# Modulation rows by transfer instead of by matmul, two layers in a new order of turns

## The chip, the cores and the metric

One core of a Trainium2 chip runs the whole program. The metric is the device time of one execution in microseconds; the median of three runs of the kernel before is 341.72 us (341.13 to 343.35).

## The reference, cut to what matters

Sixteen batches of 128 tokens and 144 features go through two transformer layers with the same conditioning vector per batch. Layer 0 has a causal attention and a SiLU MLP, layer 1 a full attention and a tanh-GELU MLP; both have 16 heads of 9 features and 576 hidden features.

```
mod = silu(c) @ Wa + ba                                    # per batch: 6 rows of 144
sh1, sc1, g1, sh2, sc2, g2 = split(mod, 6)
x = x + g1 * attention(layernorm(x) * (1 + sc1) + sh1)
x = x + g2 * mlp(layernorm(x) * (1 + sc2) + sh2)
```

## The kernel before, in words

Tokens lie on the 128 partitions. Work is cut into 16 **turns**: a turn takes two batches (a pair) through one layer. Turn t belongs to **stream** t % 4 and is the stream's turn number n = t // 4. Each of the four streams has its own SBUF tiles and its own PSUM tile `ps` of two banks, one per batch, which every product of the stream goes through. A stream takes its first pair through layer 0 (n = 0) and layer 1 (n = 1), then its second pair (n = 2, 3): `layer = n % 2`.

A turn is a chain over the engines. With the lines of the kernel:

- first norm: DVE takes statistics (L515, L519); POOL makes the root (L296, L298); TensorE spreads shift, scale and gate of each batch to 128 partitions with a matmul of a selector against the modulation rows in fp16, high and low part stacked (`modulation`, L657); ACT copies the gate to SBUF (`gates`, L392); DVE scales and shifts, with scale and shift read from PSUM (L525, L533); the result is split into fp16 high (DVE, L539) and low parts (DVE, L541, and POOL, L303 and L305);
- attention: transposes (L666 to L668), QKV (L682), again transposes (L691), scores twice, once for the row maxima (L710, DVE L579, negated and scaled by DVE in L584) and once transposed for the exponential (L734, ACT L422); in layer 0 POOL cuts the exponentials to the causal half (L326); then the products with V (L747) and the projection (L772);
- DVE multiplies by the gate (L554, into the tile `ln`), POOL adds to x (L309);
- second norm, built as the first, then the MLP (L790, ACT L443, L801), gate and addition.

The modulation rows of a layer come from `ada`: two halves for the two norms, each four f32 matmuls (L628) into the PSUM tile of stream 3, a copy by ACT (L356), and three steps of DVE (L469 adds 1 to the scale, L471 and L473 make the fp16 parts). Both layers' halves are made in the start-up.

What order the work has is written out by hand: `ORDER` holds for each engine a string with one character per step (a yield of the generator), the turn in hex or x for a start-up step. An engine takes its steps strictly in that order and waits on semaphores inside them. SyncE has no such string: it issues all loads in program order, waits for the layer-0 weights to be used up before it loads layer 1's into the same tiles (L255), and stores the results.

Of the kernel before, what the change touches and what calls it, by code (L numbers as in the profile page):

```python
# [5 lines left out]
F32 = mybir.dt.float32  # L6
F16 = mybir.dt.float16
# [42 lines left out]
MREP = 64  # L50
# [8 lines left out]
    "POOL": ("x0011021233000021301011011104422122513452320332533326637647447555488599686697776a9a979498ab8b889"  # L59
             "99b888a9adaa8dbcbc3babacdab6bb5aeebfcafeccf79ece2ed8ddffbfedecdxff"),  # L60
    "ACT": ("xxx012001xx01x12x30x000302100310021101x110113010021242111243242235223435233325233224345343163344"
            "604455744654565575442557657446565585668967667689679768977777676697a77799a9898a9b8a898899b8489b58"
            "896ba98899889aaadbaba3abdcbaadcbacbbcaadbbaacbccbxccbccbebcecfe8cfdbfecfcccdededcededefeea7fedef"
            "feddfffedeffeefddfddffdffe"),
    "DVE": ("x0xx0012011201x02010101030132131x3x12002x03020021102312112130134434x31435x4225524245224233x45434"
            "33352356565635654747746446464567656576575575478788579768699686966969189897797979772678aa8a78a8ba"
            "9baba9a90b898a959b8a898b8ba8bb39bdbdd8cadaccacaadcacbacbcccbcbdbbabdeddcceeb6dfefcfcdfeccef9ecbe"
            "feefecffffeededeeededffddfdaf7fff4defefdc8"),
    "PE": ("x021xx00x1010x010102130012010301300100200102013121110121101213002012x314231231143242213252232240"
           "354325343323423234234354234534563353456744544564454456576555464556765546576474567557865576986766"  # L70
           "76638667969578679698779677977797689697a7778798a9898a89b99a8a899b8a9988a889ba8889ba9b998b88b8a9ab"
           "daba8baacbadaab2daacbac8bbcbbacbacd4caacbbcbcacdbcbcdbecdcccbbdccefce7dcffedcefececfcecedefdef6d"
           "efddedfeefebeefeedfeddfdffedfeffcefefdfeddfadff9defffd"),
# [7 lines left out]
def first_row(turn):  # L81
    s, n = turn % STREAMS, turn // STREAMS
    return 2 * (s + STREAMS * (n // 2))
# [37 lines left out]
def two_layer_kernel(nc, x, c_rep, w_main, w_edge, w_proj, w_fc2, w_ada, edge_mask, batch_sel, out):  # L121
    ctx = ExitStack()
    with ctx:
# [19 lines left out]
        sel = sb("sel", [MREP, B], F16)  # L143
        selc = sb("selc", [MREP, B], F32)
# [5 lines left out]
        raw_main = sb("raw_main", [MAIN, COLS], F32)  # L150
        raw_edge = sb("raw_edge", [MAIN, COLS], F32)
# [5 lines left out]
        wa_sb = [sb(f"wa_sb{l}", [HROWS, 2, MOD], F32) for l in range(2)]  # L157
        mod_f = sb("mod_f", [MREP, MOD], F32)
        mod_b = [sb(f"mod_b{l}", [MREP, MOD], F16) for l in range(2)]

        gate = each("gate", [128, 2, D], F32)
        ln = each("ln", [128, 2, D], F32)
        stats = each("stats", [128, 2, 6], F32)
# [9 lines left out]
        probs = each("probs", [128, 2, NJ, NG, 128], F32)  # L173
        rden = each("rden", [128, 2, H], F32)
# [20 lines left out]
        const_in, sel_in, c_in = sem("const_in"), sem("sel_in"), sem("c_in")  # L195
# [5 lines left out]
        sel_ok, silu_ok, fill_ok = sem("sel_ok"), sem("silu_ok"), sem("fill_ok")  # L201
# [3 lines left out]
        ada_one, ada_hi, mod_ok = sem("ada_one"), sem("ada_hi"), sem("mod_ok")  # L205

        mod_ps, gate_sb = streams(sem, "mod_ps"), streams(sem, "gate_sb")
# [17 lines left out]
        def _(sp):  # L225
            def raw(l, p):
# [8 lines left out]
            def rows(n, r0, r1):  # L235
                sp.dma_start(x_all[:, r0:r1, :], x[r0:r1, :, :].rearrange("b t d -> t b d")).then_inc(x_in[n], 16)

            sp.dma_start(c_sb[:, :, :], c_rep).then_inc(c_in, 16)
            ada(0, 0)
            sp.dma_start(selc[:, :], batch_sel).then_inc(sel_in, 16)  # L240
            sp.dma_start(edge_sb[:, :], edge_mask).then_inc(const_in, 16)
            rows(0, 0, 2)
            raw(0, 0)
            rows(1, 2, 8)
            ada(0, 1)
            ada(1, 0)
            ada(1, 1)
            raw(0, 1)
            sp.dma_start(wp_sb[0][:, :, :], w_proj[0]).then_inc(wp_in[0], 16)
            sp.dma_start(w2_sb[0][:, :, :], w_fc2[0]).then_inc(wp_in[0], 16)  # L250
            rows(2, 8, B)
            sp.dma_start(wp_sb[1][:, :, :], w_proj[1]).then_inc(wp_in[1], 16)
            sp.dma_start(w2_sb[1][:, :, :], w_fc2[1]).then_inc(wp_in[1], 16)
            for p in range(2):
                sp.wait_ge(w_ok[0][p], 2)  # L255
                raw(1, p)

            for t in range(TURNS):
                s, n = t % STREAMS, t // STREAMS
                if n % 2 == 1:  # L260
                    r0 = first_row(t)
                    sp.wait_ge(x_ok[s], at(n, 2, 2))
                    sp.dma_start(out[r0:r0 + 2, :, :].rearrange("b t d -> t b d"),
                                 x_all[:, r0:r0 + 2, :]).then_inc(y_stored, 16)
            sp.wait_ge(y_stored, 16 * PAIRS)

        @block.gpsimd
        def _(pool):
            def startup():
                nc.gpsimd.memset(ident[:, :], 0.0).then_inc(zeroed, 1)  # L270
                nc.gpsimd.memset(causal[:, :, :], 0.0).then_inc(zeroed, 1)
                nc.gpsimd.memset(minus_half[:, :], -0.5).then_inc(zeroed, 1)
                nc.gpsimd.memset(eps_sb[:, :], EPS).then_inc(zeroed, 1)
                pool.wait_ge(zeroed, 4)
                nc.gpsimd.affine_select(out=ident[:, :], in_=ident[:, :], compare_op=ALU.not_equal, fill=1.0,
                                        base=0, pattern=[[-1, 128]], channel_multiplier=1).then_inc(ident_ok, 1)
                nc.gpsimd.affine_select(out=causal[:, :, :], in_=causal[:, :, :], compare_op=ALU.is_ge, fill=-1e30,
                                        base=0, pattern=[[0, NG], [-1, 128]],
                                        channel_multiplier=1).then_inc(ident_ok, 1)
# [3 lines left out]
                pool.wait_ge(fill_ok, 2 * STREAMS)  # L283
                for s in range(STREAMS):
# [3 lines left out]
                yield  # L288

            def turn(t):  # L290
                s, n = t % STREAMS, t // STREAMS
                layer, r0 = n % 2, first_row(t)

                def root(k):
# [3 lines left out]
                    nc.gpsimd.tensor_tensor(rstd[s][:, :], veps[s][:, :], minus_half[:, :], ALU.pow).then_inc(rstd_ok[s], 1)  # L298

# [7 lines left out]
                def residual(k):  # L307
                    pool.wait_ge(gated_ok[s], at(n, 2, k + 1))
                    nc.gpsimd.tensor_tensor(x_all[:, r0:r0 + 2, :], x_all[:, r0:r0 + 2, :], ln[s][:, :, :],  # L309
                                            ALU.add).then_inc(x_ok[s], 1)  # L310

                root(0)
                yield
# [5 lines left out]
                                      qk_cat[s][:, :, H:2 * H, 0:HD]).then_inc(qk_dup[s], 1)  # L319
                yield  # L320
# [12 lines left out]
                yield  # L333
                again(1)
# [7 lines left out]
        def _(act):  # L342
            def startup():
# [3 lines left out]
                act.wait_ge(ident_ok, 2)  # L347
# [3 lines left out]

                def ada(l, p):
                    act.wait_ge(ada_ps, 2 * l + p + 1)
                    wait(act, mod_ok, 2 * l + p - 1)
                    cols = slice(p * MOD // 2, (p + 1) * MOD // 2)
                    nc.scalar.copy(mod_f[:, cols], ps[STREAMS - 1][0:MREP, p, 0:MOD // 2]).then_inc(ada_sb, 1)  # L356
# [15 lines left out]
                ada(1, 0)  # L372
                yield
                ada(1, 1)
                yield
# [9 lines left out]
            def turn(t):  # L385
                s, n = t % STREAMS, t // STREAMS
                layer = n % 2

                def gates(k):
                    act.wait_ge(mod_ps[s], at(n, 2, k + 1))  # L390
                    wait(act, gated_ok[s], at(n, 2, k))
                    nc.scalar.copy(gate[s][:, :, :], ps[s][:, :, 2 * D:3 * D]).then_inc(gate_sb[s], 1)  # L392
# [6 lines left out]
                gates(0)  # L399
                yield  # L400
                h_rows(H_ATT)
                yield
                act.wait_ge(qkv_ps[s], at(n, 2, 2))
                for i in range(2):
# [14 lines left out]
                for u in range(HALVES):  # L419
                    b, j0 = u // 2, 2 * (u % 2)  # L420
                    act.wait_ge(st_ps[s], at(n, HALVES, u + 1))
                    nc.scalar.activation(probs[s][:, b, j0:j0 + 2, :, :].rearrange("p j g q -> p (j g q)"),  # L422
# [12 lines left out]
                gates(1)  # L435
                yield
# [16 lines left out]
        def _(dve):  # L453
            def startup():
# [5 lines left out]
                dve.wait_ge(sel_in, 16)  # L460
                nc.vector.tensor_copy(sel[:, :], selc[:, :]).then_inc(sel_ok, 1)
                yield

                def ada(l, p):
                    k = 2 * l + p
                    cols = slice(p * MOD // 2, (p + 1) * MOD // 2)
                    f, m = mod_f[:, cols], mod_b[l][:, cols]
                    dve.wait_ge(ada_sb, k + 1)
# [34 lines left out]
            def turn(t):  # L503
# [3 lines left out]
                def stats_of(k):  # L507
                    if k == 1:
                        dve.wait_ge(x_ok[s], at(n, 2, 1))
                    else:  # L510
                        wait(dve, x_ok[s], at(n, 2, 0))
                        if layer == 0:
                            dve.wait_ge(x_in[2 if n else min(s, 1)], 16)
# [368 lines left out]
```

## Time and profile before

| what | value |
|---|---|
| median of the runs | 341.72 us |
| profiled execution | 341.45 us, its span 339.7 us |
| TensorE busy | 307.5 us, 91% of the span |
| DVE busy | 252.3 us, 74% |
| ACT busy | 211.2 us, 62% |
| POOL busy | 131.4 us, 39% |
| granted TensorE clock, mean | 0.974 |
| data moved by DMA | 6.82 MB |

Busy is the time in which at least one instruction of the engine runs. Matmuls are pipelined and overlap, so group totals of TensorE add up to more than its busy time. The time of an execution is the span from the first to the last instruction and 1.75 us around it.

### The profile page before, as it was taken

How to read it: one execution, taken by the hardware profiler on the slowest of the kernel's cores; microseconds unless marked ns; L12 is line 12 of the kernel's file. 1: busy time of each engine (PE TensorE's matmuls, PEld its weight loads, DVE VectorE, ACT ScalarE, POOL GpSimd, SP SyncE). 2: the span in 40 equal slices, each digit the busy share in tenths (PEclk: the TensorE clock that was granted, in tenths of full speed). 3: DMA queues.
4: the chain of work that ended last, by engine and by line, in shares of the span. 5: the costliest groups of instructions: out<-in, count | busy, mean ns of one | idle time of the engine just before them, and what ended most of it. 6: DMA issues, size and time to landing. Idle time of an engine off the chain costs nothing.

```text
span 339.7 us, 9208 instructions
## 1 busy us (share of the span) xinstructions
PE 307.5 (91%) x3775; PEld 214.6 (63%) x3792; DVE 252.3 (74%) x642; ACT 211.2 (62%) x359; POOL 131.4 (39%) x254
## 2 busy tenths in 40 slices
PE   3798888999999998999999988998999998889995
PEld 0244356766667776777567755667667675666785
DVE  3758988879888977986767847976688789834731
ACT  2333667659768967596735784566776737867540
POOL 8121166335773224232502484406751234002322
PEclk9999779799999999999999999999999999959999
DMA  5940002000000000000000000000000000000001
GB/s 166 240 128 4 0 2 62 3 2 0 3 2 2 2 2 3 0 19 20 2 2 2 18 19 3 2 2 2 1 2 3 2 2 1 2 2 4 17 2 52
DMA packets 6817, 6.82 MB, mean 20 GB/s; under 512 B 648, under 2 KB 6072, under 8 KB 6776
## 3 DMA queue, kind: packets, MB, share of 16 engines
q1 hardware_dynamic: 6776, 6.24, 7.0%
q8 instruction: 30, 0.49, 0.6%
q14 instruction: 11, 0.09, 0.1%
HBM read 5.06 MB, written 1.18 MB: 18 GB/s over the span
## 4 chain that ended last, share of the span: by engine, by line
PE 71%; DVE 14%; ACT 6%; issue 4%; POOL 3%; DMA 1%; POOLq 0%; SPq 0%; DVEq 0%
PE ps L801 10%; PE ps L790 10%; PE ps L747 9%; PE ps L682 7%; PE ps L772 5%; DVE mx L579 5%; PE ps L710 5%; PE ps L734 4%; PE ps L657 4%; PE ps L705 4%; PE ps L628 3%; ACT probs L422 3%; PE ps L755 2%; PE ps L719 2%; PE ps L763 2%
## 5 line engine op out<-in xcount | busy, mean ns | idle before, releaser
L579 DVE TENSOR_REDUCE mx<-ps 128x8 f32<-128x1024 f32 x64 | 77.8, 1220 | 15.5 <-PE ps L710 15.1
L422 ACT ACTIVATE probs<-ps 128x1024 f32<-128x1024 f32 x64 | 65.1, 1029 | 15.6 <-PE ps L734 15.0
L309 POOL TENSOR_TENSOR x_all<-x_all,ln 128x288 f32<-128x288 f32 x32 | 25.3, 792 | 76.5 <-DVE ln L554 76.2
L326 POOL TENSOR_SCALAR_AFFINE_SELECT probs<-probs 128x1024 f32<-128x1024 f32 x32 | 35.8, 1126 | 19.5 <-ACT probs L422 19.5
L790 PE MATMUL ps<-hT,w 112*128 112x256 f16 (+1 forms) x320 | 42.3, 274 | 0.6 <-DVE hT L547 0.4
L801 PE MATMUL ps<-w_sb,probs 128*128 128x144 f32 x256 | 38.1, 291 | 0.0
L747 PE MATMUL ps<-probs,v_aug 128*20 128x128 f32 x1024 | 34.8, 287 | 0.9 <-ACT probs L422 0.5
L303 POOL TENSOR_TENSOR h_cat<-ln,h_cat 128x64 f16<-128x64 f32 x32 | 15.7, 490 | 50.5 <-DVE h_cat L539 50.5
L790 PEld LDWEIGHTS ps<-hT,w 112*128 112x128 f16 (+1 forms) x320 | 29.0, 99 | 8.9 <-issue 2.9
L801 PEld LDWEIGHTS ps<-w_sb,probs 128*128 128x128 f32 x256 | 33.3, 189 | 2.0 <-issue 1.0
L747 PEld LDWEIGHTS ps<-probs,v_aug 128*20 128x20 f32 x1024 | 27.7, 105 | 6.6 <-issue 2.2
L682 PE MATMUL ps<-w,hT 112*128 112x432 f16 (+1 forms) x128 | 30.7, 388 | 1.2 <-ACT hT L397 0.8
L734 PE MATMUL ps<-qkT 28*128 28x128 f16 x512 | 25.8, 220 | 5.0 <-ACT probs L422 3.1
L710 PEld LDWEIGHTS ps<-qkT 27*128 27x128 f16 x512 | 14.9, 94 | 19.8 <-issue 15.6
L710 PE MATMUL ps<-qkT 27*128 27x128 f16 x512 | 25.9, 220 | 1.5 <-DVE mx L579 0.8
L554 DVE TENSOR_TENSOR ln<-ps,gate 128x288 f32<-128x288 f32 x32 | 14.4, 454 | 17.2 <-PE ps L801 10.9
L397 ACT COPY hT<-ps 112x384 f16<-112x384 f16 x32 | 15.3, 480 | 18.7 <-PE ps L668 17.9
L428 ACT COPY qkT<-ps 128x256 f32<-128x256 f32 x32 | 11.9, 373 | 23.2 <-PE ps L747 23.1
L734 PEld LDWEIGHTS ps<-qkT 28*128 28x128 f16 x512 | 14.7, 93 | 17.1 <-ACT probs L422 7.8
L443 ACT ACTIVATE probs<-ps 128x512 f32<-128x512 f32 x32 | 18.8, 597 | 8.4 <-PE ps L790 8.2
L298 POOL TENSOR_TENSOR rstd<-veps,minus_half 128x2 f32<-128x2 f32 x32 | 22.4, 701 | 2.5
L657 PE MATMUL ps<-mod_b,sel 64*128 64x432 f16 x64 | 17.7, 365 | 4.7 <-DVE ln L554 2.5
(81 smaller groups left out, 595.4 us busy)
## 6 DMA issues: line engine op xcount, KB each, us to landing
out_dram<-x_all SPq DMA_DIRECT2D x8, 144.0 KB, 1.9
wa_sb<-w_ada_dram SPq DMA_DIRECT2D x4, 270.0 KB, 7.0
w_sb<-w_fc_dram SPq DMA_DIRECT2D x2, 360.0 KB, 8.8
x_all<-x_dram SPq DMA_DIRECT2D x1, 576.0 KB, 10.2
raw_main<-w_main_dram SPq DMA_DIRECT2D x2, 252.0 KB, 5.2
raw_edge<-w_edge_dram SPq DMA_DIRECT2D x2, 252.0 KB, 5.7
x_all<-x_dram SPq DMA_DIRECT2D x1, 432.0 KB, 5.9
raw_main<-w_main_dram SPq DMA_DIRECT2D x2, 189.0 KB, 5.4
```

What stands on the lines that cost most here:

```text
L298: nc.gpsimd.tensor_tensor(rstd[s][:, :], veps[s][:, :], minus_half[:, :], ALU.pow).then_inc(rstd_ok[s], 1)
L309: nc.gpsimd.tensor_tensor(x_all[:, r0:r0 + 2, :], x_all[:, r0:r0 + 2, :], ln[s][:, :, :], ALU.add).then_inc(x_ok[s], 1)
L326: nc.gpsimd.affine_select(out=p, in_=p, compare_op=ALU.is_ge, fill=0.0, base=0, pattern=[[0, 2 * NG], [1, 128]], channel_multiplier=-1).th ...
L422: nc.scalar.activation(probs[s][:, b, j0:j0 + 2, :, :].rearrange("p j g q -> p (j g q)"), ps[s][:, :, :].rearrange("p i k -> p (i k)"), AC ...
L579: nc.vector.tensor_reduce(mx[s][:, b, j0:j0 + 2, :].rearrange("p j g -> p (j g)"), ps[s][:, :, :].rearrange("p i (g k) -> p (i g) k", g=NG ...
L657: last = nc.tensor.matmul(ps[s][:, b, 0:3 * D], sel[:, r0 + b:r0 + b + 1].broadcast_to([MREP, 128]), mod_b[layer][:, 3 * k * D:3 * (k + 1) ...
L682: last = nc.tensor.matmul(ps[s][:, b, 0:3 * D], hT[s][0:rows, hc, b * T:(b + 1) * T], w16[layer][0:rows, wc, 0:3 * D], start=(i == 0), sto ...
L710: last = nc.tensor.matmul(ps[s][:, i, g * 128:(g + 1) * 128], qkT[s][r:r + PARTS, b, g, :], qkT[s][r:r + PARTS, b, NG + g, :], start=(laye ...
L734: last = nc.tensor.matmul(ps[s][:, i, g * 128:(g + 1) * 128], qkT[s][r:r + MROW + 1, b, NG + g, :], qkT[s][r:r + MROW + 1, b, g, :], start ...
L747: last = nc.tensor.matmul(ps[s][SLOT * j:SLOT * j + 2 * VROW, b, a * 128:(a + 1) * 128], v_aug[s][:, b, i, NJ * a + j, :], probs[s][:, b, ...
L790: last = nc.tensor.matmul(ps[s][0:n_out, k % 2, (m % 2) * TOK:(m % 2 + 1) * TOK], w16[layer][0:rows, wc, w0:w0 + n_out], hT[s][0:rows, hc, :],
L801: last = nc.tensor.matmul(ps[s][:, b, 0:D], ff_rows(s, m, 1)[0:rows, b * T:(b + 1) * T], w2_sb[layer][0:rows, m, :], start=(m == 0), stop= ...
```

## The change

- The selector, the fp16 modulation rows, `modulation` on TensorE, `gates` on ACT and the tiles `gate` and `mod_b` go. The f32 rows stay in `mod_f`, one tile per layer, batch b on partition b.
- SyncE sends, for each norm k of a turn, four transfers from SBUF to SBUF: per batch shift and scale (288 floats) and then the gate (144 floats) of one partition of `mod_f`, each to all 128 partitions of the stream's tile `rows`. It waits for `mod_ok`, for the last reader of the old shift and scale (`norm_ok`), and for that of the old gate (`gated_ok`). SyncE has an `ORDER` string now; so its waits stand in a written order among the loads and stores.
- DVE reads shift, scale and gate from `rows`; the gated product goes to a tile of its own, `gated_x`.
- A stream takes both its pairs through layer 0 (n = 0, 1) and then both through layer 1 (n = 2, 3): `layer = n // 2`. The first statistics of turn n wait for the residual of turn n - 2 in layer 1, and in layer 0 for the input alone; the orders place a turn's first norm among the steps of the turn before it.
- The fp16 high part moves from DVE to POOL (`high`), and so does the scaling of the maxima, in one instruction a turn instead of two.
- In the start-up SyncE sends the first rows of four turns ahead of the second half of layer 0's Wa and of the MLP weights. Layer 1's weights come after layer 0's, and layer 1's Wa last, into the tile of the raw weights; its two `ada` halves are made at the start of turn 7. POOL's fills are cut into one step per stream.
- All five order strings are new.

```diff
-MREP = 64
+MREP = B
...
-    return 2 * (s + STREAMS * (n // 2))
+    return 2 * (s + STREAMS * (n % 2))
...
+            def mod_row(l, r, c0, n):
+                return mod_f[l][r:r + 1, c0:c0 + n].unsqueeze(1).broadcast_to([1, 128, n])
...
+                stacked(0, 0)
+                yield
+                batches(1, 2, 8)
+                yield
+                ada(0, 1)
+                yield
+                stacked(0, 1)
+                yield
...
+            def turn(t):
...
+                layer, r0 = n // 2, first_row(t)
+                for k in range(2):
+
+                    sp.wait_ge(mod_ok, 2 * layer + k + 1)
+                    wait(sp, norm_ok[s], norm(n, k - 1, NORMED) if k else norm(n - 1, 1, NORMED))
+                    for b in range(2):
+                        sp.dma_start(rows[s][:, b, 0:2 * D], mod_row(layer, r0 + b, 3 * k * D, 2 * D)).then_inc(rows_in[s], 16)
+                    yield
+                    wait(sp, gated_ok[s], at(n, 2, k))
+                    for b in range(2):
+                        sp.dma_start(rows[s][:, b, 2 * D:3 * D], mod_row(layer, r0 + b, (3 * k + 2) * D, D)).then_inc(gate_in[s], 16)
+                    yield
...
+                def high(k):
+                    pool.wait_ge(norm_ok[s], norm(n, k, NORMED))
+                    wait(pool, turned_ps[s], turned(n, H_ATT, 1) if k else turned(n - 1, H_MLP, 1))
+                    wait(pool, edge_ok[s], at(n, 4, 2 * k))
+                    nc.gpsimd.tensor_copy(h_cat[s][:, :, HI_EDGE:LO_MAIN], ln[s][:, :, :]).then_inc(norm_ok[s], 1)
...
+                pool.wait_ge(mx_ok[s], at(n, HALVES, HALVES))
+                nc.gpsimd.tensor_scalar(qk_cat[s][:, :, 0:H, MROW].rearrange("p b (g j) -> p b g j", g=NG),
...
-                        wait(dve, x_ok[s], at(n, 2, 0))
-                        if layer == 0:
+                        if layer == 1:
+
+                            dve.wait_ge(x_ok[s], at(n - 1, 2, 0))
...
-                    dve.wait_ge(gate_sb[s], at(n, 2, k + 1))
+                    wait(dve, edge_ok[s], at(n, 4, 2 * k))
+                    dve.wait_ge(rows_in[s], 32 * at(n, 2, k + 1))
...
-                                                       scalar=mv[s][:, b, 0:1], in1=ps[s][:, b, D:2 * D],
+                                                       scalar=mv[s][:, b, 0:1], in1=rows[s][:, b, D:2 * D],
...
-                    nc.vector.tensor_tensor(ln[s][:, :, :], ps[s][:, :, 0:D], gate[s][:, :, :],
+                    wait(dve, x_ok[s], at(n, 2, k))
+                    dve.wait_ge(gate_in[s], 32 * at(n, 2, k + 1))
+                    nc.vector.tensor_tensor(gated_x[s][:, :, :], ps[s][:, :, 0:D], rows[s][:, :, 2 * D:3 * D],
...
-                modulation(0)
-                yield
+                if t == 2 * STREAMS - 1:
+                    pe.wait_ge(gated_ok[s], at(n, 2, 0))
+                    for p in range(2):
+                        ada(1, p)
+                    yield
```

## Rows read from the trace of the kernel before

**Rows 1.** Stretches of the span: busy us (instructions) per engine, granted clock, DMA.

```profile
30.00:332.00 302.00, 280.63 (x3661) 201.94 (x3678) 233.21 (x579) 200.94 (x336) 116.77 (x205) 0.97 0.02 6
332.00:339.70 7.70, 4.05 (x31) 3.49 (x30) 1.28 (x3) 0.38 (x1) 2.33 (x3) 0.98 0.19 57
10.00:20.00 10.00, 9.66 (x25) 3.38 (x26) 6.95 (x25) 2.02 (x7) 2.27 (x6) 1.00 1.07 262
```

**Rows 2.** The page's chain that ended last, by engine and by line.

```profile
PE 71%; DVE 14%; ACT 6%; issue 4%; POOL 3%; DMA 1%; POOLq 0%; SPq 0%; DVEq 0%
PE ps L801 10%; PE ps L790 10%; PE ps L747 9%; PE ps L682 7%; PE ps L772 5%; DVE mx L579 5%; PE ps L710 5%; PE ps L734 4%; PE ps L657 4%; PE ps L705 4%; PE ps L628 3%; ACT probs L422 3%; PE ps L755 2%; PE ps L719 2%; PE ps L763 2%
```

**Rows 3.** Stretches again, of the modulation matmuls (L657) alone.

```profile
0.00:15.20 15.20, 2.34 (x6) 0.70 (x6) 1.00 0.80 192
...
30.00:332.00 302.00, 15.41 (x58) 3.35 (x58) 0.97 0.02 6
```

**Rows 4.** What TensorE waited for: us in total, times, longest.

```profile
PE ps L734 <- ACT probs L422: 3.1, 7, 0.6
PE ps L657 <- DVE ln L554: 2.5, 5, 0.8
PE ps L705 <- DVE mx L579: 2.2, 5, 0.8
...
PE ps L666 <- POOL h_cat L305: 1.3, 4, 0.5
```

**Rows 5.** Timeline of the start-up: start, length in us, what [idle before].

```profile
3.71 0.46 SPq L228 DMA_DIRECT2D raw_main<-w_main_dram  x1
...
4.89 3.11 PE L628 MATMUL ps<-wa_sb,sc_sb 73*64 73x432 f32 x4 [4.89 <-DMA wa_sb<-w_ada_dram]
...
8.04 0.51 ACT L356 COPY mod_f<-ps 64x432 f32<-64x432 f32 x1 [4.79 <-PE ps L628]
...
8.59 0.23 DVE L469 TENSOR_SCALAR mod_f<-mod_f 64x144 f32<-64x144 f32 x1 [2.02 <-ACT mod_f L356]
...
15.25 0.36 PE L666 MATMUL ps<-ident,h_cat 128*112 128x128 f16 x1
...
19.45 3.14 PE L628 MATMUL ps<-wa_sb,sc_sb 73*64 73x432 f32 x4
...
27.45 1.67 PE L628 MATMUL ps<-wa_sb,sc_sb 73*64 73x432 f32 x4
```

**Rows 6.** Transfers by line: queue, count, KB each, median us to landing.

```profile
out_dram<-x_all SPq DMA_DIRECT2D x8, 144.0 KB, 1.9
```

**Rows 7.** Groups by line: busy us, mean ns | idle before, releasers.

```profile
L326 POOL TENSOR_SCALAR_AFFINE_SELECT probs<-probs 128x1024 f32<-128x1024 f32 x32 | 35.8, 1126 | 19.5 <-ACT probs L422 19.5
...
L525 DVE SCALAR_TENSOR_TENSOR ln<-x_all,mv,ps 128x144 f32<-128x144 f32 x64 | 20.3, 359 | 1.3 <-ACT gate L392 0.8
...
L303 POOL TENSOR_TENSOR h_cat<-ln,h_cat 128x64 f16<-128x64 f32 x32 | 15.7, 490 | 50.5 <-DVE h_cat L539 50.5
...
L541 DVE TENSOR_TENSOR h_cat<-ln,h_cat 128x224 f16<-128x224 f32 x32 | 14.1, 441 | 1.1
...
L392 ACT COPY gate<-ps 128x288 f32<-128x288 f32 x32 | 12.7, 399 | 8.8 <-PE ps L657 8.5
...
L539 DVE CAST h_cat<-ln 128x288 f16<-128x288 f32 x32 | 11.8, 370 | 1.1
...
L317 POOL COPY qk_cat<-qk_cat 128x288 f16<-128x288 f16 x16 | 8.9, 554 | 19.8 <-ACT qk_cat L408 19.8
...
L305 POOL COPY h_cat<-h_cat 128x64 f16<-128x64 f16 x32 | 7.8, 243 | 0.0
...
L584 DVE TENSOR_SCALAR qk_cat<-mx 128x16 f16<-128x16 f32 x32 | 7.3, 228 | 1.1
```

**Rows 8.** DVE's low part and POOL's subtraction beside it: ns min/median/max.

```profile
L541 DVE TENSOR_TENSOR h_cat<-ln,h_cat x32: 391/393/1165, 12.9 to 326.3; 128x224 f16<-128x224 f32 x32
...
L303 POOL TENSOR_TENSOR h_cat<-ln,h_cat x32: 303/512/517, 13.0 to 326.4; 128x64 f16<-128x64 f32 x32
```

More of the change, by code:

```diff
@@ L65 @@
[L65 to L73, printed above, removed]
+    "SP": ("xxx1032xxx031xxx15022314260445xx35769578746a98876b9aabcb98cd3aebc4f8d6ae7dfcd01effe5e92dxcbd8bfc"
+           "fae9"),
@@ L156, in two_layer_kernel @@
         w2_sb = [sb(f"w2_sb{l}", [128, FCH, D], F32) for l in range(2)]
[L157 to L161, printed above, removed]
+        mod_f = [sb(f"mod_f{l}", [MREP, MOD], F32) for l in range(2)]
+        rows = each("rows", [128, 2, 3 * D], F32)
         ln = each("ln", [128, 2, D], F32)
+        gated_x = each("gated_x", [128, 2, D], F32)
         stats = each("stats", [128, 2, 6], F32)
@@ L233, in ada, with batches @@
                 sp.dma_start(wa_sb[l][:, :, cols], w_ada[l][:, :, cols]).then_inc(wa_in[l][p], 16)
-            def rows(n, r0, r1):
+            def batches(n, r0, r1):
                 sp.dma_start(x_all[:, r0:r1, :], x[r0:r1, :, :].rearrange("b t d -> t b d")).then_inc(x_in[n], 16)
[L238 to L241, printed above, removed]
@@ L264, in _ @@
                                  x_all[:, r0:r0 + 2, :]).then_inc(y_stored, 16)
+                    yield
+            run(ORDER.get("SP", ""), startup(), turn)
             sp.wait_ge(y_stored, 16 * PAIRS)
@@ L282, in startup @@
                     nc.gpsimd.memset(v_aug[s][:, :, :, :, :], 0.0).then_inc(fill_ok, 1)
-                pool.wait_ge(fill_ok, 2 * STREAMS)
-                for s in range(STREAMS):
+                    if s == 0:
+                        nc.gpsimd.memset(causal[:, :, :], 0.0).then_inc(zeroed, 1)
+                        pool.wait_ge(zeroed, 4)
+                        nc.gpsimd.affine_select(out=causal[:, :, :], in_=causal[:, :, :], compare_op=ALU.is_ge,
+                                                fill=-1e30, base=0, pattern=[[0, NG], [-1, 128]],
+                                                channel_multiplier=1).then_inc(ident_ok, 1)
+                    pool.wait_ge(fill_ok, 5 * s + 2)
                     for i in range(2):
@@ L333, in turn @@
                 yield
+                high(1)
+                yield
                 again(1)
@@ L342, in _, with ada @@
         def _(act):
+            def ada(l, p):
+                act.wait_ge(ada_ps, 2 * l + p + 1)
+                cols = slice(p * MOD // 2, (p + 1) * MOD // 2)
+                nc.scalar.copy(mod_f[l][:, cols], ps[STREAMS - 1][0:MREP, p, 0:MOD // 2]).then_inc(ada_sb, 1)
             def startup():
@@ L386, in turn @@
                 s, n = t % STREAMS, t // STREAMS
[L387 to L392, printed above, removed]
+                layer = n // 2
                 def h_rows(what):
@@ L397, in h_rows @@
                     nc.scalar.copy(hT[s][:, :, 0:T], src).then_inc(turned_sb[s][0], 1)
-                gates(0)
-                yield
+                if t == 2 * STREAMS - 1:
+                    for p in range(2):
+                        ada(1, p)
+                    yield
                 h_rows(H_ATT)
@@ L510, in stats_of @@
                     else:
-                        wait(dve, x_ok[s], at(n, 2, 0))
-                        if layer == 0:
+                        if layer == 1:
+                            dve.wait_ge(x_ok[s], at(n - 1, 2, 0))
+                        else:
                             dve.wait_ge(x_in[2 if n else min(s, 1)], 16)
+                    wait(dve, norm_ok[s], norm(n, k, 0))
                     for b in range(2):
@@ L562, in turn @@
                 yield
+                low(0)
+                yield
+                if t == 2 * STREAMS - 1:
+                    for p in range(2):
+                        ada(1, p)
+                    yield
                 h_rows(H_ATT)
@@ L610, in turn @@
                 yield
+                low(1)
+                yield
                 h_rows(H_MLP)
@@ L619, in _, with ada @@
         def _(pe):
-            def startup():
-                def ada(l, p):
-                    k = 2 * l + p
-                    pe.wait_ge(wa_in[l][p], 16)
-                    wait(pe, ada_sb, k - 1)
-                    cols = slice(p * MOD // 2, (p + 1) * MOD // 2)
-                    rows = HALF + 1
-                    for c in range(2):
-                        last = nc.tensor.matmul(ps[STREAMS - 1][0:MREP, p, 0:MOD // 2], sc_sb[:, c, :],
-                                                wa_sb[l][0:rows, c, cols], start=(c == 0), stop=(c == 1))
-                    last.then_inc(ada_ps, 1)
+            def ada(l, p):
+                k = 2 * l + p
+                pe.wait_ge(wa_in[l][p], 16)
+                wait(pe, ada_sb, k - 1)
+                cols = slice(p * MOD // 2, (p + 1) * MOD // 2)
+                rows = HALF + 1
+                for c in range(2):
+                    last = nc.tensor.matmul(ps[STREAMS - 1][0:MREP, p, 0:MOD // 2], sc_sb[:, c, :],
+                                            wa_sb[l][0:rows, c, cols], start=(c == 0), stop=(c == 1))
+                last.then_inc(ada_ps, 1)
+            def startup():
                 pe.wait_ge(silu_ok, 1)
@@ L648, in turn, with turn_h @@
                 s, n = t % STREAMS, t // STREAMS
-                layer, r0 = n % 2, first_row(t)
-                def modulation(k):
-                    pe.wait_ge(mod_ok, 2 * layer + k + 1)
-                    if n == 0 and k == 0 and s == STREAMS - 1:
-                        pe.wait_ge(ada_sb, 4)
-                    wait(pe, gated_ok[s], at(n, 2, k))
-                    for b in range(2):
-                        last = nc.tensor.matmul(ps[s][:, b, 0:3 * D], sel[:, r0 + b:r0 + b + 1].broadcast_to([MREP, 128]),
-                                                mod_b[layer][:, 3 * k * D:3 * (k + 1) * D], start=True, stop=True)
-                    last.then_inc(mod_ps[s], 1)
-                def turn_h(k):
+                layer, r0 = n // 2, first_row(t)
+                def turn_h(k):
+                    wait(pe, gated_ok[s], at(n, 2, k))
                     pe.wait_ge(edge_ok[s], at(n, 4, 2 * k + 2))
                     pe.wait_ge(norm_ok[s], norm(n, k, LO))
+                    if n == 0 and k == 0:
+                        pe.wait_ge(consts_ok, 2)
+                        pe.wait_ge(ones_ok, 1 + 3 * STREAMS)
+                    if t % STREAMS == STREAMS - 1 and n < 2 and k == 0:
+                        pe.wait_ge(ada_sb, 2 * (n + 1))
                     for b in range(2):
@@ L672, in turn @@
                 terms = ((0, 0, MAIN), (0, 1, MAIN), (1, 0, MAIN), (2, 2, 3 * EDGE))
-                modulation(0)
-                yield
+                if t == 2 * STREAMS - 1:
+                    pe.wait_ge(gated_ok[s], at(n, 2, 0))
+                    for p in range(2):
+                        ada(1, p)
+                    yield
                 turn_h(0)
@@ L774, in turn @@
                     last.then_inc(pj_ps[s], 1)
-                yield
-                modulation(1)
                 yield
@@ L856, in _layout @@
     c_rep = np.zeros((HROWS, 2, MREP), c.dtype)
-    for p in range(2):
-        c_rep[:HALF, :, 32 * p:32 * p + B] = c.T.reshape(2, HALF, B).transpose(1, 0, 2)
+    c_rep[:HALF] = c.T.reshape(2, HALF, B).transpose(1, 0, 2)
     a["c_rep"] = c_rep
```

169 lines of the change are left out of this document (76 added, 93 removed).

## Prediction

> **What bounds the kernel now.** The whole span comes first [rows 1]: from 30 to 332 us TensorE is busy 280.6 of 302 us, DVE 233.2, ACT 200.9, POOL 116.8. Before that stretch it is a start-up, behind it a drain of 7.7 us. The chain that ended last [rows 2] says the same: 71% of it lies on TensorE, 14% on DVE, 6% on ACT, 3% on POOL. So what TensorE no longer issues is worth nearly its own length between 30 and 332 us, and what leaves DVE or ACT is worth only what it did to TensorE's 302 - 280.6 = 21.4 us of gaps. The modulation matmuls (L657) are 3.7% of that chain, 12.6 us of 339.7.
>
> The profiled execution took 341.45 us around a span of 339.7; the median of the runs shown is 341.72, 0.27 above. I work against 341.45.
>
> **The change, part by part.**
>
> **Modulation matmuls go.** Sixteen turns have two norms of two matmuls each: 64 instructions. Between 30 and 332 us 58 of them hold TensorE for 15.41 us, the other six for 2.34 us in the start-up [rows 3]. The chain holds at least 12.6 - 2.3 = 10.3 us of the 58. I take 15.4, because TensorE is the fullest engine in that stretch; 10.3 is the low end. Ahead of them stand waits of 2.5 us for DVE's gating product, and ahead of the h transposes 1.3 us for POOL [rows 4]; the first has lost its instruction, and the second belongs to norms that now finish earlier in half the cases. I take 3.8 together, from 2 to 4.
>
> **The first norm under the MLP.** Today the next turn's first modulation needs the PSUM tile that the MLP's result still fills, its gate overwrites the old gate, and, every second turn, its input is that very result. After the change it needs none of the three, so statistics, scaling and splitting of turn n+1 run while the MLP of turn n is on TensorE. That takes one of two norms per turn out of the stream's own chain, but three other streams fill TensorE meanwhile, so most of it is hidden already. What it may return is part of the 17.6 us of gaps left (21.4 - 3.8): nothing to all. I take 2 us, for the largest named waits left are the softmax's, 3.1 and 2.2 us [rows 4].
>
> **Start-up** [rows 5]. The first Wa matmuls end at 8.0 us; ACT's copy ends at 8.6, DVE's +1 takes 0.23, so the first rows can be sent at 8.9. Two issues and a landing of 1.9 us [rows 6] give 11.6; two scalings of 0.36 us for each of two batches [rows 7] 13.0; POOL's new high part 0.5, then DVE's low part 0.4 beside POOL's copies 0.7: transposes at 14.3 where they now begin at 15.25. That is 1 us. Of the four Wa products, the two of layer 1 leave the start-up (3.1 us at 19.45, 1.7 us at 27.45), and the second of layer 0 moves from ahead of the first transposes to behind the first QKV product (3.1 us). Together: -1.0 - 4.8 + 3.1 = -2.7 us. The same two products return before turn 7, at the fast rate of the last one: 2 x 1.67 = +3.3 us. SyncE sends layer 0's second Wa half and the MLP weights behind four waits for the first rows; a whole attention lies ahead of their first use, and it issued a transfer in 0.46 us, so I cost that at nothing; if they were late, the first second norm or the first MLP product would wait.
>
> **Other engines.** ACT loses 32 gate copies of 399 ns (12.7 us). DVE loses 32 casts of 370 ns and 32 scalings of 228 ns (19.1 us); the two scaling passes (359 ns) read the rows from SBUF instead of PSUM. POOL gains the casts and 16 scalings of the maxima: by its copy of the same 288 elements (554 ns) 17.7 us, plus about 0.3 x 16 = 5 us, on 116.8 of 302. Each lies beside TensorE's work and costs nothing in the sum. The cover is the other three streams; without it a high part waits up to one causal cut of 1126 ns on POOL's queue [rows 7].
>
> A rule speaks against the SBUF operands. First the rows: DVE's low part, which has two SBUF inputs, takes 391 ns at least and once 1165, 0.77 more; POOL's subtraction beside it has 303 at least and 512 in the middle [rows 8]. By its mean of 441 [rows 7], DVE lost 50 ns on each. With 128 such scalings that is 6.4 us of DVE's slack, and the sum stays. The Trainium skill, "SBUF — State Buffer", section "Who interferes with whom", says that a DVE instruction with two SBUF inputs and a GpSimd instruction that reads SBUF exclude each other for a whole instruction. The trace agrees with that for the one long case; were it so in each of 128, for 512 ns each, DVE would gain 66 us and stand at 280 of 302, level with TensorE.
>
> **The row transfers** are the unknown. Each turn sends, per norm and batch, 288 floats and then 144 floats of one partition to 128: 147,456 and 73,728 bytes. There are 64 of each, together 14.2 MB, from 9 us to about 300 us: 49 GB/s are needed. Low end of the price: the one SBUF-to-elsewhere transfer of the trace, the output, moves 144 KB in 1.9 us [rows 6], and in the start-up the sixteen DMA engines moved 262 GB/s [rows 1]; by these everything is hidden, rows being sent an attention or an MLP ahead of use. High end: sixteen engines read one partition, and if that gives one engine's share, 262/16 = 16.4 GB/s, a pair of row transfers takes 18 us, a pair of gates 9, and all of them 865 us. No row shows one partition read 128 times. I take the low end, because the output row is nearest in source, size and packet, and keep the other for the range.
>
> **Sum:** -15.4 - 3.8 - 2.0 - 2.7 + 3.3 = -20.6: 341.45 - 20.6 = 320.9, against the median the same: **321 us**. This case's own range is 305 (all 21.4 us of gaps given back) to 336 (10.3 us for the matmuls, no gap given back, the start-up's and turn 7's +0.6, and 4 us more of waiting on POOL).
>
> **Rivals.** *One partition feeds sixteen DMA engines too slowly* (slower than before). Place: the wait for the rows ahead of each scaling. Neighbouring turns' rows lie in partitions two apart, and if two of them are served side by side at 16.4 GB/s each, 14.2 MB take 432 us; with 11 us ahead of the first and 16 us of MLP and drain behind the last that is 459 us; served singly, near 890. It decides from below 49 GB/s, and then TensorE idles in every turn. For it: there are 128 reads of one line; against it: nothing but the output row. The Trainium skill, "SBUF — State Buffer", section "Door 1: The DMA port swizzle", gives four partitions one port with 27.6 GB/s measured; by that the transfers would take 513 us one at a time, an estimate from that page. No run here shows it yet.
>
> *POOL's queue takes the wait's place.* Two more stops (high part, scaled maxima) per norm and turn behind cuts of 1.13 us: 32 + 16 stops, a third of them late by 1.2 us, would put 19 us into TensorE's gaps: 340 us, no change. Against it: POOL stays at 46% of the stretch.
>
> *The first norm was hidden anyway*, and gaps stay: -10.3 - 2.7 + 3.3 - 2 = 330 us. It lies inside the forecast's own range and shares its chance.
>
> **How the numbers follow.** Forecast with that last rival 0.50; slow rows 0.42 (of this, a tenth or so of the whole only mildly late, 345 to 380); POOL's queue 0.08. The range from 305 to 480 holds the first and last cases and the slow rows with two partitions side by side, and leaves out 0.2: rows served singly, and a little below 305. The likeliest case's own range is 305 to 336. One per cent (3.4 us) is about what a measurement tells from no change: faster 0.50, within it 0.07, slower 0.43.
>
> **What would show it.** Right: no modulation matmuls, TensorE's busy time near 290 us, rows landing in 2 to 4 us, idle time ahead of the scalings near none, first transposes near 14 us. Wrong: rows landing in 8 us or more, DVE's scalings idle behind DMA, DMA's share of the span high at few GB/s, a TensorE share far under 80% and a lower granted clock (that is the slow-row rival); or the transposes of h or of the maxima waiting for POOL by over 10 us in all.

## The result, and the profile after

The changed kernel takes 549.0 us (543.1 to 549.8, four runs) where the kernel before takes 341.5: a ratio of 1.603, 95% interval 1.592 to 1.615. The profiled execution took 549.77 us around a span of 548.1. In all that follows a median is that of all runs of a kernel, and a ratio leaves out runs over 1.5% longer than the kernel's fastest one.

The page of the changed kernel: busy time by engine, the DMA queue (packets, MB, share of sixteen engines), the chain that ended last.

```profile
PE 327.4 (60%) x3728; PEld 234.4 (43%) x3728; DVE 228.4 (42%) x569; ACT 200.3 (37%) x326; POOL 149.2 (27%) x302
...
q1 hardware_dynamic: 25128, 20.37, 62.5%
...
SPq 34%; DMA 29%; PE 20%; DVE 10%; POOL 3%; issue 3%; ACT 1%; POOLq 0%; DVEq 0%
DMA rows<-mod_f 26%; SPq L290 17%; SPq L286 16%; DVE mx L624 4%; DMA probs<-w_ada_dram 3%; PE ps L714 3%; PE ps L782 2%; PE ps L807 2%; PE ps L740 2%; PE ps L745 2%; PE ps L669 1%; PE ps L834 1%; PE ps L823 1%; DVE ln L572 1%; DVE gated_x L593 1%
```

Set beside [rows 2], the chain has moved from TensorE (71% there, 20% here) to the row transfers and SyncE, which issues them: 59% lie on `rows<-mod_f` and on lines L290 and L286. No engine is busy for more than 60% of the span.

The same kernel in two stretches, in the columns of [rows 1]: the start, when the first rows are on their way, and what corresponds to 30 to 332 us before.

```profile
15.20:30.00 14.80, 2.48 (x10) 1.12 (x10) 2.30 (x9) 0.48 (x1) 1.91 (x5) 1.00 0.82 27
30.00:532.00 502.00, 310.95 (x3626) 223.48 (x3627) 218.51 (x526) 192.98 (x311) 135.16 (x259) 0.78 0.63 36
```

In the first line the sixteen DMA engines are 82% busy and move 27 GB/s; in the start-up of before they moved 262 GB/s [rows 1]. Nearly nothing but rows is under way then. Over the whole, 14.2 MB of rows between the first issue at 8.9 us and the last at 531 are 27 GB/s too, but there as a mean of busier and idler stretches. TensorE's granted clock is 0.78 in the second line, after 0.97 before, a mean of its two levels: from 80 to 100 us, busy for 19.0 of 20 us, it had 1.00 (2.4 GHz); from 110 to 150 us, busy for 10.4 of 40, it had 0.50 (1.2 GHz). So it is busy longer than before (310.95 us against 280.6) with 64 matmuls fewer, but it is no longer what sets the time.

The transfers by name in the changed kernel, with KB and median us to landing, as [rows 6]:

```profile
rows<-mod_f SPq DMA_DIRECT2D x64, 144.0 KB, 13.0
rows<-mod_f SPq DMA_DIRECT2D x64, 72.0 KB, 8.5
out_dram<-x_all SPq DMA_DIRECT2D x8, 144.0 KB, 2.0
```

The output still lands in 2.0 us. A row transfer of the same 144 KB, whose bytes leave a single partition, takes 13.0.

Who waits for them, in us, times and longest: DVE's part, then SyncE's own queue.

```profile
DVE ln L564 <- DMA rows<-mod_f: 150.7, 16, 19.3
DVE gated_x L593 <- DMA rows<-mod_f: 75.4, 7, 22.1
```

```profile
SPq L290 <- DVE gated_x L593: 79.8, 9, 30.4
SPq L108 <- DVE ln L572: 60.2, 6, 29.6
SPq L294 <- POOL x_all L351: 43.0, 4, 20.4
```

DVE stands 226 us behind rows, 23 times. SyncE in turn waits for DVE to release the tiles that the next rows overwrite (L290, and L108, the line of the helper `wait`), and for POOL's additions before it stores results (L294). These waits of SyncE are no sign of a second cause by themselves: the first experiment below has them as long, and is fast.

The start of the changed kernel, in the form of [rows 5]:

```profile
8.06 0.51 ACT L397 COPY mod_f<-ps 16x432 f32<-16x432 f32 x1 [5.03 <-PE ps L669]
...
8.85 30.08 SPq L286 DMA_DIRECT2D rows<-mod_f  x8
...
22.07 0.65 DVE L564 SCALAR_TENSOR_TENSOR ln<-x_all,mv,rows 128x144 f32<-128x144 f32 x2 [10.46 <-DMA rows<-mod_f]
...
24.55 0.36 PE L695 MATMUL ps<-ident,h_cat 128*112 128x128 f16 x1 [16.53 <-POOL h_cat L347]
...
32.14 0.65 DVE L564 SCALAR_TENSOR_TENSOR ln<-x_all,mv,rows 128x144 f32<-128x144 f32 x2 [7.74 <-DMA rows<-mod_f]
...
38.97 5.39 SPq L238 DMA_DIRECT2D probs<-w_ada_dram  x1
...
53.21 3.06 PE L669 MATMUL ps<-probs,sc_sb 73*16 73x432 f32 x4 [17.92 <-DMA probs<-w_ada_dram]
```

The rows are ready to leave at 8.85 us, as forecast. A pair needs 10 us from the one before it (22.07 to 32.14), against the 18 us that the prediction held as the high end, and eight issues hold SyncE for 30 us. The second half of Wa stands in the same queue, is issued at 38.97 us, and TensorE waits 17.9 us for it: the later weights, which the prediction put at nothing, are dear only because the transfers ahead of them are. In the first experiment below, with fast rows, this half is issued at 13.91 us and its products start at 18.33 us with no such wait.

### The profile page after: what moved, and what is told of

It is laid out like the page before. It is cut to its first block, busy times and chain, and to the rows that moved or that the text cites. A ratio compares the mean times of both kernels' runs of the same rounds, so it can differ in the third digit from the quotient of the medians.

```text
span 548.1 us, 9204 instructions
## 1 busy us (share of the span) xinstructions
PE 327.4 (60%) x3728; PEld 234.4 (43%) x3728; DVE 228.4 (42%) x569; ACT 200.3 (37%) x326; POOL 149.2 (27%) x302
## 2 busy tenths in 40 slices
DMA packets 25170, 20.95 MB, mean 38 GB/s; under 512 B 2696, under 2 KB 24424, under 8 KB 25128
## 3 DMA queue, kind: packets, MB, share of 16 engines
q1 hardware_dynamic: 25128, 20.37, 62.5%
## 4 chain that ended last, share of the span: by engine, by line
SPq 34%; DMA 29%; PE 20%; DVE 10%; POOL 3%; issue 3%; ACT 1%; POOLq 0%; DVEq 0%
DMA rows<-mod_f 26%; SPq L290 17%; SPq L286 16%; DVE mx L624 4%; DMA probs<-w_ada_dram 3%; PE ps L714 3%; PE ps L782 2%; PE ps L807 2%; PE ps L740 2%; PE ps L745 2%; PE ps L669 1%; PE ps L834 1%; PE ps L823 1%; DVE ln L572 1%; DVE gated_x L593 1%
## 5 line engine op out<-in xcount | busy, mean ns | idle before, releaser
L564 DVE SCALAR_TENSOR_TENSOR ln<-x_all,mv,rows 128x144 f32<-128x144 f32 x64 | 21.9, 384 | 150.9 <-DMA rows<-mod_f 150.7
L695 PE MATMUL ps<-ident,h_cat 128*112 128x128 f16 x64 | 16.7, 274 | 83.9 <-DVE gated_x L593 56.7
L340 POOL CAST h_cat<-ln 128x288 f16<-128x288 f32 x32 | 13.8, 431 | 162.2 <-DVE ln L572 162.2
L823 PE MATMUL ps<-hT,w 112*128 112x256 f16 (+1 forms) x320 | 49.8, 310 | 8.1 <-DVE hT L584 7.9
L593 DVE TENSOR_TENSOR gated_x<-ps,rows 128x288 f32<-128x288 f32 x32 | 14.3, 452 | 86.9 <-DMA rows<-mod_f 75.4
L438 ACT COPY hT<-ps 112x384 f16<-112x384 f16 x32 | 15.2, 478 | 94.4 <-PE ps L697 94.4
L695 PEld LDWEIGHTS ps<-ident,h_cat 128*112 128x112 f16 x64 | 10.4, 162 | 90.6 <-DVE gated_x L593 59.6
L351 POOL TENSOR_TENSOR x_all<-x_all,gated_x 128x288 f32<-128x288 f32 x32 | 25.2, 795 | 72.5 <-DVE gated_x L593 72.2
L798 PE MATMUL ps<-ident,o_nat 128*72 128x128 f32 x64 | 15.1, 340 | 41.0 <-DVE o_nat L638 40.7
L740 PE MATMUL ps<-causal,identb 128*128 128x512 bf16 x64 | 22.3, 435 | 21.4 <-DVE qkT L618 16.7
L479 ACT COPY onT<-ps 73x256 f32<-73x256 f32 x32 | 11.2, 368 | 53.5 <-PE ps L798 53.0
```

The source lines that it names most:

```text
L740: nc.tensor.matmul(ps[s][:, i, :], identb[:, :], causal[:, :, :], start=True, stop=False, skip_group_check=True)
L823: last = nc.tensor.matmul(ps[s][0:n_out, k % 2, (m % 2) * TOK:(m % 2 + 1) * TOK], w16[layer][0:rows, wc, w0:w0 + n_out], hT[s][0:rows, hc, :],
```

## The experiments

Three theories stood after the result. **A**: the bytes out of one group of SBUF partitions are limited to some 27 GB/s, so source placement decides. **B**: SyncE's written order and its waits hold the rows up. **C**: the number of descriptors or transfers does.

**Same transfers, source spread over 128 partitions.** All rows are one constant here; all else stays.

```
 def mod_row(l, r, c0, n):
-    return mod_f[l][r:r + 1, c0:c0 + n].unsqueeze(1).broadcast_to([1, 128, n])
+    return flat[:, c0 % (3 * D):c0 % (3 * D) + n]     # flat: [128, 3*D], every row 0.5
```

> The row transfers keep their number, size, order and waits, but read a constant tile of 128 partitions, each partition its own copy, instead of one partition 128 times (the modulation is a constant, so the output is not the reference's). Theory A (one partition read 128 times is the limit, about 27 GB/s): a transfer of 144 KB lands in 2 to 4 us instead of 13, the kernel takes 310 to 335 us. Theory B (the written order of SyncE and its waits hold the rows back): order and waits are unchanged, so over 480 us. Theory C (16,384 more descriptors in all, wherever they read): unchanged, 540 to 550 us.

311.7 us, ratio 0.912 (0.908 to 0.917) to before: order, waits, transfers, bytes and descriptors (25,128 packets in either trace) are those of the changed kernel, and 237 us are gone. B and C fall as causes of their own. The profiled execution of this kernel took 319.07 us, more than its median, so its stretches are not set against those of before; its single durations and waits are used. The transfers of this kernel, then who waits for them on DVE, then SyncE's own waits:

```profile
rows<-flat SPq DMA_DIRECT2D x64, 144.0 KB, 2.1
rows<-flat SPq DMA_DIRECT2D x64, 72.0 KB, 2.0
```

```profile
DVE gated_x L596 <- DMA rows<-flat: 1.0, 1, 1.0
DVE ln L567 <- DMA rows<-flat: 0.9, 1, 0.9
```

```profile
SPq L292 <- DVE gated_x L596: 91.1, 11, 16.7
SPq L108 <- DVE ln L575: 70.7, 7, 34.5
```

The 144 KB land in 2.1 us where they took 13.0, and DVE's 226 us of waiting are 1.9. The same 14.2 MB cross the sixteen engines, under cover. SyncE still waits 91 and 71 us for DVE, as in the changed kernel, and here that costs nothing that can be seen.

**Spread source, and rows sent only once per stream.** On top of the last: transfers for n = 0, k = 0 alone; later norms use the same constant, and DVE's waits ask for the first rows alone (those two lines are not shown here).

```
+    if n > 0 or k > 0:
+        yield
+        yield
+        continue
```

> As the run with the wide source, but each stream gets its rows once, at the start; all later row transfers are left out (a constant modulation). All theories: the floor of the rest of the change. The prediction's sum without its row term says 321 us; if the other terms were wrong too it is over 335. The difference to the run with the wide source is what 14.2 MB of well-spread transfers cost: A says under 8 us.

312.9 us, ratio 0.909 (0.903 to 0.914), the same as with all of them (0.912). So spread transfers cost nothing that can be measured; the low end of the price was right for such a source.

**Half of the bytes per row, same count.** Only the scale (144 floats) is sent instead of shift and scale, and DVE reads it for both: 9.4 MB in place of 14.2.

```
-sp.dma_start(rows[s][:, b, 0:2 * D], mod_row(layer, r0 + b, 3 * k * D, 2 * D))
+sp.dma_start(rows[s][:, b, D:2 * D], mod_row(layer, r0 + b, 3 * k * D + D, D))
```

> The kernel after, with one partition read 128 times as there, but of shift and scale only the scale's 144 floats are sent (the shift is left out, so the output is not the reference's): as many transfers and descriptors, in the same order with the same waits, and 9.4 MB instead of 14.2 MB. Theory A (bytes out of one partition group at about 27 GB/s): 9.4 MB take some 345 us, the kernel 370 to 420 us. Theory C (a price for each transfer or descriptor): unchanged, 535 to 550 us. Theory B (waits and order of SyncE): unchanged within 5%.

423.6 us, ratio 1.232 (1.219 to 1.245): 125 us less for 4.7 MB less, so bytes decide and not the number of descriptors, which is unchanged. It is 4 us over my bound. The 9.4 MB at 27 GB/s would be 350 us; DVE waits 104 us for rows here, in place of 226, so the rows no longer set the pace throughout. The transfers of this kernel, all of one size now:

```profile
rows<-mod_f SPq DMA_DIRECT2D x128, 72.0 KB, 7.4
```

**One batch per group of four partitions.** Batch r sits on partition 4 (r % 8) + 64 (r // 8); the source is still one partition per transfer.

```
-MREP = B
+MREP = 128
+    r = 4 * (r % 8) + 64 * (r // 8)       # in mod_row, and c_rep's columns likewise
```

> The full kernel after, but batch b's modulation row lies on partition 4 * (b % 8) + 64 * (b // 8), so that no two batches share the partitions 0 to 3, 4 to 7 and so on; each transfer still reads one partition. Theory A with transfers that follow each other strictly: 540 to 550 us, no change. Theory A with transfers side by side on different partition groups: the two of a pair overlap, 290 to 420 us. B and C: 540 to 550 us.

422.3 us, ratio 1.233 (1.224 to 1.242), 2 us over my bound. Neighbouring transfers now overlap: the landing falls from 13.0 us to 8.5, and the stretch from 15.2 to 30 us moves 63 GB/s in place of 27. A row's landing is still four times that from 128 partitions (2.1 us). This kernel's stretches, then its transfers:

```profile
15.20:30.00 14.80, 4.11 (x14) 1.56 (x14) 3.77 (x14) 1.54 (x4) 2.82 (x8) 1.00 0.77 63
30.00:404.00 374.00, 291.14 (x3596) 214.51 (x3612) 215.37 (x518) 191.07 (x308) 133.39 (x254) 0.85 0.51 47
```

```profile
rows<-mod_f SPq DMA_DIRECT2D x64, 144.0 KB, 8.5
rows<-mod_f SPq DMA_DIRECT2D x64, 72.0 KB, 4.7
```

**The two batches of a pair on p and p + 32.** As the last, with 4 (r // 2) + 32 (r % 2): every pair has groups of its own, but the two lie 32 apart.

> The full kernel after, with the two batches of a pair on partitions p and p + 32 (p = 4 * the pair's number), so no two batches share a group of four partitions, but by the page's map the two of a pair share a port and different pairs do not. If the limit belongs to four neighbouring partitions: as the run in which each batch has its own port, 415 to 430 us. If p and p + 32 share it, as the map says: the two of a pair go one after the other again and only different turns overlap, 450 to 530 us.

509.5 us, ratio 1.489 (1.478 to 1.501), 87 us over the version with a group for each batch. Its stretches and transfers:

```profile
15.20:30.00 14.80, 2.49 (x10) 1.13 (x10) 2.42 (x10) 0.48 (x1) 1.92 (x5) 1.00 0.74 39
30.00:488.00 458.00, 300.05 (x3618) 218.35 (x3619) 217.05 (x525) 192.72 (x311) 135.00 (x259) 0.82 0.61 39
```

```profile
rows<-mod_f SPq DMA_DIRECT2D x64, 144.0 KB, 12.0
rows<-mod_f SPq DMA_DIRECT2D x64, 72.0 KB, 7.6
```

A pair 32 partitions apart is served almost as one group (landing 12.0 us against 13.0); pairs 4 apart are not. The Trainium skill, "SBUF — State Buffer", section "Door 1: The DMA port swizzle", gives partitions p to p + 3 and p + 32 to p + 35 (p = 0, 4, ... 28) one port, and one such port 27.6 GB/s; the traces agree in both, with these landings and with the 27 GB/s of the changed kernel from 15.2 to 30 us.

**The modulation matmuls put back** on the spread source, two for each norm, into the PSUM tile that the transposes then overwrite:

```
+for b in range(2):
+    nc.tensor.matmul(ps[s][:, b, 0:3 * D], ident16[0:64, :], flat[0:64, 0:216].bitcast(F16), start=True, stop=True)
```

> The run with the wide source, with two matmuls of the old modulation's shape (64 partitions, 432 columns, fp16) put back on TensorE ahead of the h transposes of each norm, 64 in all; their results are overwritten, the modulation is a constant as there. What it adds over the wide source's 311.7 us is the price of the modulation matmuls in this order: 15 us by the prediction's term (327 us), 10 us by its low end (322 us), under 4 us if TensorE's gaps swallow them.

328.9 us, ratio 0.963 (0.957 to 0.970). From 0.912 that is 0.051 of 341.5, or 17.3 us for the 64. By the two intervals this can be 15 to 20. They stand behind the wait for the finished norm here, where in the kernel before they stood ahead of the scaling. Their row in this kernel, in the columns of [rows 7]:

```profile
L698 PE MATMUL ps<-flat,ident 64*128 64x432 f16 x64 | 18.5, 371 | 10.1 <-POOL h_cat L349 6.1 <-DVE gated_x L596 1.9 <-DVE h_cat L581 1.5
```

**Rows by way of DRAM.** SyncE writes each finished half of `mod_f` to DRAM and reads the rows back, each from one DRAM row.

```
+if (t, k) in ((1, 0), (1, 1), (9, 0), (8, 1)):
+    half = slice(3 * k * D, 3 * (k + 1) * D)
+    sp.dma_start(scratch[layer][:, half], mod_f[layer][:, half]).then_inc(scratch_ok, 16)
+sp.wait_ge(scratch_ok, 16 * (2 * layer + k + 1))
 ...
-    return mod_f[l][r:r + 1, c0:c0 + n].unsqueeze(1).broadcast_to([1, 128, n])
+    return scratch[l][r:r + 1, c0:c0 + n].broadcast_to([128, n])
```

> The full kernel after, but each finished half of the modulation (16 x 432 floats) is first written to DRAM, and the row transfers read one DRAM row 128 times. Theory A as a limit of SBUF's side: 320 to 350 us, a little more for the extra write (2 to 4 us at the start). Theory A as a limit of any one line read 128 times: over 450 us. B and C: 540 us or more.

320.1 us, ratio 0.942 (0.934 to 0.950). One row read 128 times is cheap if it lies in DRAM: it is not the repetition that costs, but the single SBUF partition as the source. The transfers and DVE's waits in this kernel:

```profile
rows<-scratch SPq DMA_DIRECT2D x64, 144.0 KB, 3.2
```

```profile
DVE ln L569 <- DMA rows<-scratch: 7.9, 6, 2.3
DVE gated_x L598 <- DMA rows<-scratch: 1.4, 1, 1.4
```

**Every row on eight partitions.** `c_rep` holds each batch's column eight times, 4 partitions apart, so the same Wa products give eight copies of each row, and a transfer reads each copy 16 times. (The lines that make `c_rep` and `MREP` wider are not shown here.)

```
+    p = r % 4 + 32 * (r // 4 % 2) + 64 * (r // 8)
-    return mod_f[l][r:r + 1, c0:c0 + n].unsqueeze(1).broadcast_to([1, 128, n])
+    return mod_f[l][p:p + 29:4, c0:c0 + n].unsqueeze(1).broadcast_to([8, 16, n])
```

> Every batch's modulation row is computed on eight partitions 4 apart (8 copies of the conditioning vector in c_rep, 128 columns in the Wa products instead of 16), and each of the 128 transfers reads its row from the eight, 16 times each, instead of from one partition 128 times. Order, waits, bytes and descriptors as in the changed kernel; the full result is computed. Theory A (bytes out of one group of partitions at about 28 GB/s): eight groups give up to some 220 GB/s, a 144 KB row lands in 2 to 3.5 us, median 308 to 318 us, at or below the version with DRAM rows (320.1). If instead the groups overlap as badly as two did when each batch had its own group (47 to 63 GB/s together): landing 4 to 7 us and 325 to 400 us. Theory B or C (order of SyncE, number of descriptors): near 549.

318.2 us, ratio 0.924 (0.917 to 0.932): the lowest ratio of the versions that compute the full result, at the upper end of what I expected. DVE's waits in it, then SyncE's issues and DVE's first scaling (ns min/median/max, first and last start):

```profile
DVE ln L565 <- DMA rows<-mod_f: 6.0, 5, 2.5
DVE gated_x L594 <- DMA rows<-mod_f: 1.1, 1, 1.1
```

```profile
L287 SPq DMA_DIRECT2D rows<-mod_f x64: 604/604/837, 9.0 to 286.2; - x64
L565 DVE SCALAR_TENSOR_TENSOR ln<-x_all,mv,rows x64: 353/362/1227, 12.7 to 300.8; 128x144 f32<-128x144 f32 x64
```

Of 226 us of waiting 7.1 are left, with the source still in SBUF and 128 reads for a row, 16 of each copy. From 10 to 14 us, with rows under way, the DMA moves 163 GB/s. The profile gives no landing for these transfers, so the 2 to 3.5 us are not shown directly; the first scaling starts 3.7 us after the first row's issue, where the spread source needs 2.8. Nor are the descriptors quite the same: the trace has 24,104 packets in place of 25,128. With these two points open, a version built on A does what A says.

## Why the prediction was wrong

**The step that failed** is the price of the row transfers: "I take the low end, because the output row is nearest in source, size and packet". The size was the same, and the source was also SBUF. The packet was not: the output goes as packets of 576 bytes, a row of shift and scale as packets of 1,152. The two also differ in where they go, DRAM against SBUF, and in that the output leaves 128 partitions at once and a row leaves one. This last decides, for the experiment that changes the source alone shows it: 2.1 us from 128 partitions, 13.0 from one. The other premise of the text was right: 49 GB/s were needed. It had 27.

**The rival was the case that came**, one partition feeding sixteen engines too slowly, with all the signs that the prediction listed for it: landing over 8 us, scalings idle behind DMA, a DMA share of 82% at 27 GB/s in the first stretch, TensorE at 60% and a lower clock. Its number was off, in two steps. The unit price was one engine's share, 16.4 GB/s, where one group of partitions gives 27. And I let two neighbouring turns be served side by side; but turns 0 and 1, 2 and 3, and so on have their four batches on one group of four partitions, which gave 27 GB/s in all. The range ended at 480 for the second of these two steps. With the first alone put right, two turns side by side would have had 54 GB/s, more than the 49 needed, and this rival would have forecast no loss.

14.2 MB at 27 GB/s are 524 us, and with the same 11 and 16 us around them 551, against 549 measured. That agreement is partly luck, because the transfers do not follow each other without a break. In some stretches nothing but rows is issued and the DMA moves over 40 GB/s, more than one group's 27; in others SyncE waits, as shown above, and sends nothing. Two stretches of the changed kernel show it:

```profile
80.00:90.00 10.00, 9.69 (x176) 7.07 (x174) 7.40 (x13) 9.06 (x16) 8.31 (x9) 1.00 0.01 2
250.00:260.00 10.00, 0.00 (x0) 0.00 (x0) 0.73 (x5) 0.00 (x0) 0.88 (x2) 0.50 0.77 41
```

The Trainium skill, "SBUF — State Buffer", section "Door 1: The DMA port swizzle", gives 27.6 GB/s for one port; by that an estimate is 513 us for the transfers one at a time and, with those 27 us, 540. The measured 549 us are within 2% of it, and the agreement is partly luck here too.

**The rest of the sum** can be read from the spread source, which is this change with cheap rows: 311.7 us, where 321 was forecast.

- Modulation matmuls: 15.4 forecast, with 10.3 as the low end; 17.3 when put back, close to the 18.5 us that they are busy. So they lay on the path for the most part. How much is the clock's is open: it was 0.973 to 0.978 with them and 0.986 to 0.988 without.
- Start-up: first transposes at 14.3 forecast. They begin at 14.13, in the timeline of the spread source:

```profile
8.84 5.03 SPq L288 DMA_DIRECT2D rows<-flat  x8
...
11.65 0.65 DVE L567 SCALAR_TENSOR_TENSOR ln<-x_all,mv,rows 128x144 f32<-128x144 f32 x2
...
14.13 0.35 PE L698 MATMUL ps<-ident,h_cat 128*112 128x128 f16 x1 [6.12 <-POOL h_cat L349]
```

- POOL's queue, the third case: it did not come. Outside the start-up TensorE's longest wait for POOL in the spread source is 0.5 us. The high part takes 430 ns, not the 554 it was costed at, and DVE's scaling 389 ns, 30 more than with PSUM operands [rows 7], within the 50 that it was given. That mean is made by a few: the median is 362 ns and the longest 1192, and that one began while POOL's causal cut (L377) ran and ended 0.16 us after it. So long cases like the one that the prediction read in [rows 8] are here too, but they are few. The waits of TensorE and two lines by line, in the same kernel (the 6.1 us are the wait ahead of the first transposes, the 5.0 us that ahead of the first Wa product, 4.9 us in [rows 5]):

```profile
PE ps L698 <- POOL h_cat L349: 6.1, 1, 6.1
PE ps L672 <- DMA probs<-w_ada_dram: 5.0, 1, 5.0
...
PE ps L757 <- POOL qk_cat L368: 1.3, 4, 0.5
```

```profile
L567 DVE SCALAR_TENSOR_TENSOR ln<-x_all,mv,rows 128x144 f32<-128x144 f32 x64 | 22.2, 389 | 1.5 <-DMA rows<-flat 0.9
...
L342 POOL CAST h_cat<-ln 128x288 f16<-128x288 f32 x32 | 13.8, 430 | 29.6 <-DVE ln L575 29.4
```

- What is left: of 29.8 us gained, 17.3 are the matmuls, and 12.5 belong to the waits behind them, the first norm under the MLP, the start-up and turn 7, for which 5.2 were forecast (3.8 + 2.0 + 2.7 - 3.3). How the 12.5 divide, and how much of them is the granted clock, 0.986 to 0.988 in that kernel's compared runs and 0.970 to 0.983 in those of before beside them, was not tried: each of these parts lives in the five order strings, and taking one out means writing them anew. This stays open.

## What to carry to other kernels

Before a DMA spreads one SBUF row to all partitions, ask from how many partitions its bytes leave, not only how many bytes there are: here the partitions of one group of four gave 27 GB/s, and 128 partitions landed the same row in 2.1 us instead of 13.0. Compute the row on several partitions that lie in different groups (eight, 4 apart, were enough, and cost no further matmul), or write it to DRAM once and read it from there. And a nearest row is near only if it agrees in the property that could be the limit; where a rival turns on just that property, its price belongs in the forecast, or the range has to hold its worst case.

## What was not expected of the hardware

- Sources in different groups overlap in SyncE's one queue, but by less than their number: with a group for each batch, eight rows of eight groups were issued from 8.9 to 26.6 us, and the stretch from 15.2 to 30 us moved 63 GB/s, little over twice the 27 of one group. How many of them were under way at once is not shown.
- The issue itself takes longer while slow transfers are ahead of it; whether a full queue is the reason is not shown. This row of the changed kernel shows SyncE's instruction (ns min/median/max) at up to 5.4 us; it issued a transfer in 0.46 us before [rows 5], and a row in 0.57 in the median from the spread source:

```profile
L286 SPq DMA_DIRECT2D rows<-mod_f x64: 469/2420/5400, 8.8 to 512.3; - x64
```

  So a slow transfer delays not only its own readers but all that stands behind it on the issuing engine, as Wa's second half showed: issued at 38.97 us, and at 13.91 us with the spread source.
